# Sparse attention: four buffers for a tile's 32 best scores, and a new order of two small sums on ScalarE

**Trace summary.** How to read it: one execution, slowest core, us unless ns; L and a number is a source line. 1 busy time by engine, 2 the same in 40 slices (tenths; PEclk the granted TensorE clock), 3 DMA queues, 4 the chain that set the end, 5 groups by cost and what they waited for, 6 DMA issues and landing times. The chain is left out here.

```text
span 2012.6 us, 32093 instructions
## 1 busy us (share of the span) xinstructions
PE 1780.6 (88%) x11034; PEld 1493.7 (74%) x11034; DVE 1362.4 (68%) x2840; ACT 847.1 (42%) x1532; POOL 1125.3 (56%) x891
## 2 busy tenths in 40 slices
PE   5999999999289999999999994888788886999997
PEld 4778777778289999999999994774555554666665
DVE  4677667676446666666666432758888888788885
ACT  4332233331046666666665311433555444443442
POOL 2445444553377777777777203732444434788886
PEclk9999999999589999999999997999999998999999
DMA  2001100100365666566556882310000000000000
GB/s 89 11 22 43 43 29 25 33 32 32 126 221 194 204 212 195 192 205 211 195 195 209 308 312 71 88 36 0 1 1 1 1 0 1 1 11 22 11 22 21
DMA packets 57595, 182.38 MB, mean 91 GB/s; under 512 B 6550, under 2 KB 35478, under 8 KB 42134
## 3 DMA queue, kind: packets, MB, share of 16 engines
q1 hardware_dynamic: 41622, 155.02, 22.8%
q0 software_dynamic: 6144, 16.79, 2.6%
q10 hardware_dynamic: 9728, 9.31, 1.3%
HBM read 157.89 MB, written 23.20 MB: 90 GB/s over the span
## 5 line engine op out<-in xcount | busy, mean ns | idle before, releaser
L1529 POOL TENSOR_TENSOR up_lo<-up_raw,up_hi 128x1024 fp32r<-128x1024 f32 x124 | 296.9, 2405 | 46.3 <-ACT up_hi L1303 45.0
L1536 POOL TENSOR_TENSOR down_lo<-down_raw,down_hi 128x2048 fp32r<-128x2048 f32 x31 | 143.8, 4637 | 100.2 <-ACT down_hi L1321 100.2
L1443 DVE SCALAR_TENSOR_TENSOR silu<-tanh,gate_ps 128x512 f32<-128x512 f32 x124 | 85.3, 688 | 159.8 <-ACT tanh L1352 159.8
L1213 PE MATMUL up_ps<-x_hi,up_hi 128*128 128x256 f32 x496 | 147.8, 298 | 9.1 <-DVE h_lo L1396 7.7
L2150 PE MATMUL out_ps<-v,keptT 128*128 128x256 f32 x512 | 135.0, 423 | 15.4 <-ACT keptT L2271 15.4
L1303 ACT CAST up_hi<-up_raw 128x1024 fp32r<-128x1024 f32 x124 | 131.3, 1060 | 40.8 <-DMA up_raw<-in_gupT 40.8
L1213 PE MATMUL gate_ps<-x_hi,up_hi 128*128 128x256 f32 x496 | 141.2, 285 | 6.4 <-issue 6.4
L1231 PE MATMUL y_ps<-down_hi,h_hi 128*128 128x256 f32 x496 | 143.3, 289 | 0.0
L1215 PE MATMUL up_ps<-x_lo,up_hi 128*128 128x256 f32 x496 | 141.3, 285 | 0.0
L1216 PE MATMUL up_ps<-x_hi,up_lo 128*128 128x256 f32 x496 | 141.2, 285 | 0.0
L1215 PE MATMUL gate_ps<-x_lo,up_hi 128*128 128x256 f32 x496 | 141.0, 284 | 0.0
(11 more groups left out here) (378 smaller groups left out, 5330.7 us busy)
## 6 DMA issues: line engine op xcount, KB each, us to landing
up_raw<-in_gupT SPq DMA_DIRECT2D x68, 1024.0 KB, 5.4
down_raw<-in_downT SPq DMA_DIRECT2D x34, 1024.0 KB, 5.0
xs<-dispatch SPq DMA_DIRECT2D x31, 256.0 KB, 2.7
expert_out<-y_out ACTq DMA_DIRECT2D x31, 256.0 KB, 4.7
up_one<-in_gupT SPq DMA_DIRECT2D x6, 1024.0 KB, 6.8
up_two<-in_gupT SPq DMA_DIRECT2D x6, 1024.0 KB, 7.6
xT<-in_xT SPq DMA_DIRECT2D x8, 512.0 KB, 3.6
xin<-in_x SPq DMA_DIRECT2D x8, 512.0 KB, 3.8
```

The source lines that it names most:

```text
L1213: nc.tensor.matmul(out, up_hi[:, m, cols], x_hi[:, d, :], start=(d == 0), stop=False)
L1529: nc.gpsimd.tensor_tensor(up_lo[:, tiles, :], up_raw[:, n * G * PIECE:(n + 1) * G * PIECE].rearrange("p (m n) -> p m n", m=G), up_hi[:, ti ...
L1536: nc.gpsimd.tensor_tensor(down_lo[:, :, :], down_raw[:, :].rearrange("p (m n) -> p m n", m=NMF), down_hi[:, :, :].bitcast(F32), ALU.subtra ...
```

**Old kernel.**

| | us |
|---|---|
| median of 3 runs (lowest to highest) | 2015.46 (2014.09 to 2017.23) |
| profiled execution, its own time | 2014.5 |
| span of the profile | 2012.6 |
| TensorE (PE) busy in the span | 1780.6 (88%) |
| VectorE (DVE) busy | 1362.4 (68%) |
| GpSimd (POOL) busy | 1125.3 (56%) |
| ScalarE (ACT) busy | 847.1 (42%) |
| first search of the sparse attention starts at | 1360.4 |
| last total of the sparse attention starts at | 1712.0 |

**Reference program.**

```python
def _L1_attn_ref(x, Wq, bq, Wk, bk, Wv, bv):
    TOP_K = 32
    q = jnp.einsum('bse,fe->bsf', x, Wq) + bq
    k = jnp.einsum('bse,fe->bsf', x, Wk) + bk
    v = jnp.einsum('bse,fe->bsf', x, Wv) + bv
    scores = jnp.einsum('bqe,bke->bqk', q, k)
    topk_vals, topk_idx = jax.lax.top_k(scores, TOP_K)
    ...
    sparse_scores = jnp.zeros_like(scores).at[b_idx, s_idx, topk_idx].set(topk_vals)
    denom = sparse_scores.sum(axis=-1, keepdims=True) + 1e-10
    attn = sparse_scores / denom
    return jnp.einsum('bqk,bke->bqe', attn, v)
...
x = _layernorm(x + _L1_attn_ref(x, ...), axis=-1)
```

**Patch.** The buffers of `best` go from two to four, so the first search of tile t waits for the total of tile t-4 in place of tile t-2. On ScalarE the total of a tile goes ahead of its mark, and the row sum of the layer norm (`add_up`) goes behind the copy of the next scores (`keep_scores`). No operation is added or removed.

```diff
-        best = sb("best32", [P, 2, TOPK])
+        best = sb("best32", [P, 4, TOPK])
...
                 def eight(t, r):
-                    return best[:, t % 2, 8 * r:8 * r + 8]
+                    return best[:, t % 4, 8 * r:8 * r + 8]
...
                         dve.wait_ge(scores_in, t + 1)
-                        if t >= 2:
-                            dve.wait_ge(summed, t * 2 - 3)
+                        if t >= 4:
+                            dve.wait_ge(summed, t * 2 - 7)
...
-                    nc.scalar.activation(best_copy[:, :], best[:, t % 2, :], ACT.Identity,
+                    nc.scalar.activation(best_copy[:, :], best[:, t % 4, :], ACT.Identity,
                                          accum_out=total[:, t % 2:t % 2 + 1]).then_inc(summed, 1)
...
                 def slot(t):
                     if t >= 2:
+                        total_of(t - 2)
                         mark(t - 2)
-                        total_of(t - 2)
+                    if t + 1 < NT:
+                        keep_scores(t + 1)
                     if t >= 3:
                         add_up(t - 3)
-                    if t + 1 < NT:
-                        keep_scores(t + 1)
                     if t >= 2:
                         turn(t - 2)
...
                 def last_slot():
                     act.wait_ge(scored, NT)
+                    total_of(NT - 2)
                     mark(NT - 2)
-                    total_of(NT - 2)
                     add_up(NT - 3)
                     size_x(0)
                     turn(NT - 2)
+                    total_of(NT - 1)
                     mark(NT - 1)
-                    total_of(NT - 1)
                     add_squares(NT - 3)
```

**Predicted.** VectorE sets the attention's pace, waiting in a ring with ScalarE; once cut, ScalarE's own ring comes next. 24 us gained, less about 5 for weights and 7 for long products, is about 12 off: 2003.5 us, range 1992 to 2013.

**Effect.** New time over old: 0.9888, so faster.

| | before | after |
|---|---|---|
| median of four runs, us (lowest to highest) | 2016.35 (2014.09 to 2018.08) | 1993.51 (1991.83 to 1995.54) |
| span of the profile, us | 2012.6 | 1993.3 |
| ratio, 95% interval | | 0.9888 (0.9871 to 0.9905) |

The kernel became 1.1% faster, 22.8 us by the medians and 19.3 us by the two profiles. Nearly all of it is in the sparse attention: from ScalarE's first mark to the 31st it took 329.6 us before (1374.86 to 1704.50) and 310.8 us after (1374.21 to 1685.04), 18.8 us less.

What follows compares the result with a forecast made beforehand.

Steps and rivals of the forecast that it cites:

- the gain stops far short of the wait: Sparse attention: of the first search's 46.5 us wait for ScalarE's total, not all comes off, since ScalarE's own ring comes next.
- the two sums: On ScalarE, the total (0.21 us) and row sum (0.40 us) leave GpSimd's selection time and enter ScalarE's ring.
- the gain of a plain slot: Attention slot: 1.42 us of slack ahead of the mark, less 0.21 and 0.40, about 0.8 us; thirty slots give 24 us.
- long products: TensorE's product by v at 4.89 against 3.69 us takes 1.2 us of slack in some six slots, 7 us.
- The slots with a weight: Twelve of thirty attention slots also copy a weight, 0.36 us or somewhat more each, taking about 5 us back.
- the way to the other side: Long products in every second slot, some longer still, leave the ring no shorter; time near 2020 us; slower given 0.06.

**Why the prediction was right, and where its sum was too small.**

**The main cause.** Before the change VectorE's first search of a tile waited for ScalarE's total of two tiles back, that total stood behind a mark, and the mark waited for VectorE's last removal. The two engines stopped for each other once a slot, about 1.5 us each, and a slot took 10.93 us. The change breaks this ring, and the slot falls to 10.00 us, which ScalarE's own ring takes: mark, GpSimd's selection, copy of the next scores, row sum, copies of the transposes, TensorE's product by v, weighing, total, next mark. The attention thereby became 18.8 us shorter between the first mark and the 31st, and the profile's span 19.3. Either part of the change breaks the ring: with the new order alone and two buffers the slot was 10.00 us as well (ratio to the kernel before 0.991, against 0.989 for the whole change; the intervals overlap), and with the four buffers alone it was 9.41 us (0.981).

**Right: the gain stops far short of the wait.** Before the change the first searches waited 46.5 us for the totals; the prediction held that not all of it would come off, because ScalarE's ring comes next. In the trace after, the mark starts right behind the total with no idle time, and every slot without a weight or a slowed product is 10.00 us long. The Trainium skill says in "PSUM — Partial Sum Buffer", section "Engine vs sequencer instructions", that the queue of ScalarE is strictly first in, first out. The trace agrees: the total of the next tile starts 0.37 us after the weighing of the one before, although the last search that it needs had ended at least 6.6 us earlier.

**Right: the two sums were moved into that ring and cost what they last.** The total was set at 0.21 us and the row sum at 0.40. With the row sum put back ahead of the copy of the scores the plain slot went from 10.00 to 9.61 us and the kernel from a ratio of 0.989 to 0.983; with the total put back behind the mark as well, 9.41 us and 0.981 (those two intervals overlap; the 0.2 us are read from the traces). So the reordering gives away about 0.6 us a slot: of the 38 us that the four buffers bring alone, 19.9 us by the spans of the two profiles, about 15 by the two ratios.

**Mis-sized: the gain of a plain slot.** It was put at 1.42 - 0.21 - 0.40 = 0.81 us; it measured 10.93 - 10.00 = 0.93. ScalarE's slack was not the 1.42 us of idle time shown ahead of the mark but 1.52: the ring without the wait for VectorE is 9.04 us from mark to weighing and 0.37 us from weighing to the next instruction, 9.41 of 10.93. The idle time in a row counts from the end of the instruction before, and here the next one started a little ahead of that end, 0.37 us into a weighing of 0.47. The 0.12 us by which the forecast fell short are 3.6 us over thirty slots.

**Mis-sized: what long products had already cost.** The prediction charged the slots in which the product by v runs long only to the kernel after, 7 us. There they cost 6.4 us (five slots, the first included: 0.80, 1.76, 1.70, 1.58 and 0.59 us over their neighbours). But the kernel before lost 1.7 us to them too, 329.6 - 30 x 10.93, which the sum left out. The slots with a weight cost 12 x 0.36 = 4.3 us, where 5 was set.

**The sum, corrected.** Thirty slots at 0.93 us are 27.9 us. 27.9 - 4.3 - 6.4 + 1.7 = 18.9 us, against 18.8 in the traces and about 12 forecast. By the medians it was 22.8 us with an interval of about 19 to 26, so the traces' 19.3 lies at its lower edge.

**Fallen: the way to the other side.** The prediction's strongest rival was a time near 2020 us, if long products came in every second slot. There were five in thirty, and the time was 1993.51 us.

**Left out: that one of the two parts works alone.** The prediction gave the removed wait to the buffers and counted the order as a cost only. The order alone takes the mark out from between removal and total: with it and two buffers the kernel took 1995.97 us, within the noise the whole of the measured gain.

**What to carry to other kernels.**

When two engines wait for each other once in a slot, add up each engine's own loop without its waits for the other: the longer one is the next limit, and the gain is the slot minus that, not the wait that goes away (0.93 of 1.5 us here). Small work on the engine that will set the pace belongs where that engine has to wait anyway: moving 0.6 us out of such a place cost 0.6 us a slot. A large sum of waits in a row proves nothing by itself: with two buffers and the new order 24.4 us of the same wait were left, and the slot of 10.00 us was no longer than with none.

**What the hardware showed beside that.**

TensorE's granted clock fell less often in the kernels whose slots are shorter. Before the change one such fall, 2 us a line (the stretch and its length, busy us of PE, PEld, DVE, ACT and POOL, then the granted clock, the DMA share and GB/s):

```profile
1555.00:1557.00 2.00, 1.41 (x10) 1.15 (x8) 2.00 (x3) 2.00 (x5) 0.00 (x0) 0.95 0.02 4
1557.00:1559.00 2.00, 2.00 (x6) 1.55 (x6) 2.00 (x3) 0.54 (x3) 1.12 (x4) 0.50 0.03 8
1559.00:1561.00 2.00, 2.00 (x8) 1.65 (x7) 2.00 (x6) 0.17 (x1) 0.00 (x0) 0.69 0.00 0
1561.00:1563.00 2.00, 2.00 (x7) 1.16 (x7) 0.85 (x1) 1.32 (x2) 0.73 (x1) 1.00 0.00 0
```

At 0.50 the engine is at the lower of its two levels, 1.2 GHz, and the product by v that runs there took 5.38 us in place of 3.69. TensorE had waited 1.80 us ahead of the transposes that came before it, but so it had ahead of many products that did not run long: that wait was 1.8 to 2.1 us in most slots before the change, and about 0.8 us after it, but for the first slot (5.5 us) and three at the end (4.2 us), whose products all ran long. Of the products up to the 30th, eleven ran long before the change, five after, four with the order alone, three with the row sum put back and three with the buffers alone; the mean granted clock from 1380 to 1660 us was 0.95 before and 0.98 to 0.99 in the other four. The Trainium skill states in "TensorE: Matmul & The Clock Gate", section "What's actually happening", that the gate goes by how busy the engine has been of late. The counts agree with that, but no run here changed TensorE's idle time by itself, so that isn't shown to be the cause of the longer products.
